# First constants by another queue, PSUM homes for the first column, unsplit kept hops, and another last normalisation in a two-layer graph kernel

## The diff under test

- Head: W_q, W_k, W_msg, b_msg and gate_bias are loaded on ScalarE's queue ahead of its adjacency loads, with a semaphore of their own; the other constants go behind the first half chunk on SP's queue. The first column's messages go to `lg[0]` and its keys to `lg[1]` instead of `hop_ps`; the keys no longer wait for the messages' transposes. The broadcast of the vectors moves to `acc`, behind all that.
- Tail: seven blocks of hops are kept back instead of eight, so four more tiles fall into range 7; none of the kept hops is split. The part of y that they need whole goes through DRAM (`y_late`). The steps of the last range's first-layer result are scheduled earlier.
- End: for the last column, VectorE scales the rows and adds the bias straight from PSUM, in two halves; ScalarE takes the square root (its table loaded ahead by a one-column activation), VectorE the reciprocal; each of the two normalises half, and two queues store it.

```diff
-KEPT_BACK = 8
+KEPT_BACK = 7
...
-        if t.v in SPLIT_V and t.col < NC - 1:
+        if t.v in SPLIT_V and not kept:
...
-LAST = dict(MID, relu=3, rows=4, rows_rd=4, stat1=5, inv1=5, norm1a=7, norm1b=7, gamma=8, affine=9, stat2=10, inv2=10,
-            norm2a=12, norm2b=12, ya=13, yb=13, x1=13, yt0=15, yadd0=15, yt1=15, yadd1=16)
+LAST = dict(MID, upd=2, relu=2, rows=3, rows_rd=3, stat1=4, inv1=4, norm1a=5, norm1b=5, gamma=5, affine=5, stat2=9, inv2=9,
+            norm2a=10, norm2b=10, ya=11, yb=11, x1=11, yt0=14, yadd0=15, yt1=14, yadd1=15)
...
+            for dst, src in ((w_q, W_q), (w_k, W_k), (w_msg, W_msg)):
+                act.dma_start(dst[:, :], src).then_inc(first_in, DMA)
+            act.dma_start(bm_col[:, :], b_msg.rearrange("(d o) -> d o", o=1)).then_inc(first_in, DMA)
+            act.dma_start(gb_col[:, :], gate_bias.rearrange("(a b) -> a b", b=1).to_broadcast([P, 1])
+                          ).then_inc(first_in, DMA)
             for n in range(NAT):
                 load_chunk(act, n, (2, 3))
-            act.wait_ge(const_in, 12 * DMA)
...
-            pe.wait_ge(const_in, 12 * DMA)
             pe.wait_ge(made, 5)
-            nc.tensor.matmul(lg[0][:, 0:3 * D], ones_row, vec_rows, start=True, stop=True).then_inc(vec_ps, 1)
+            pe.wait_ge(first_in, 5 * DMA)
...
             m_columns(0)
-            m_rows(0)
             pe.wait_ge(wg_rd, 1)
             k_columns(0)
-            pe.wait_ge(vec_done, 1)
+            m_rows(0)
+            pe.wait_ge(const_in, 7 * DMA)
+            nc.tensor.matmul(acc[:, 0:3 * D], ones_row, vec_rows, start=True, stop=True).then_inc(vec_ps, 1)
             logits(0)
...
+            def load_late():
+                sp.wait_ge(yl_kept, DMA)
+                sp.wait_ge(hop_done, max(last_use(f) for f in range(len(fused_loads)) if f % 2 == late) + 1)
+                sp.dma_start(y_f[late][:, :], yl_dram).then_inc(yl_in, DMA)
...
+            def last_root():
+                act.wait_ge(var3, NC)
+                nc.scalar.activation(root[:, 0:KT], mv[:, :, 1], ACT.Sqrt, bias=eps_col[:, :]).then_inc(sd_rd, 1)
+
+            def last_norm():
+                act.wait_ge(inv3, NC)
+                act.wait_ge(out_done[1], A * DMA * (NC // 2 - 1))
+                normalise(f_o[1], f_t[1], HALVES[0]).then_inc(o_rd, 1)
+                act.wait_ge(o_late, 1)
+                store_half(act, 1)
...
+            def last_rows():
+                t = f_t[1]
+                dve.wait_ge(o_rd, NC - 2)
+                for half in range(2):
+                    dve.wait_ge(z_ps, NC + half)
+                    for k in HALVES[half]:
+                        nc.vector.scalar_tensor_tensor(out=t[:, tile_at(k)], in0=lg[1][:, tile_at(k)],
+                                                       scalar=dinv[:, (NC - 1) * KT + k:(NC - 1) * KT + k + 1],
+                                                       in1=vec_all[:, 2, :], op0=ALU.mult, op1=ALU.add)
...
+                nc.vector.scalar_tensor_tensor(out=t, in0=t, scalar=0.0, in1=f_res[1], op0=ALU.max, op1=ALU.add)
...
+                moments(t).then_inc(var3, 1)
...
+                nc.vector.reciprocal(rs[:, 0:KT], root[:, 0:KT]).then_inc(rs_rd, 1)
+                dve.wait_ge(rs_rd, 1)
+                nc.vector.scalar_tensor_tensor(out=nmr[:, :], in0=mv[:, :, 0], scalar=-1.0, in1=rs[:, 0:KT],
+                                               op0=ALU.mult, op1=ALU.mult).then_inc(inv3, 1)
...
+                for k in HALVES[1]:
+                    last = nc.vector.tensor_scalar(f_o[1][:, tile_at(k)], t[:, tile_at(k)], rs[:, k:k + 1], nmr[:, k:k + 1],
+                                                   ALU.mult, ALU.add)
```

More of the change, by code:

```diff
@@ L116, in add_chunk, with hop @@
         self.chunks.append(Chunk(block, col, buf, len(older), len(self.tiles)))
-    def hop(self, t, step, bank):
+    def hop(self, t, step, bank, kept=False):
         t.hop = len(self.hops)
@@ L163, in add_tail @@
             for b, col, v in units[n:n + 2]:
-                self.hop(self.tile(b, col, v, True, step), step, b % 2)
+                self.hop(self.tile(b, col, v, True, step), step, b % 2, kept=True)
         for _ in range(12):
@@ L182, in build @@
     ys_dram = nc.dram_tensor("y_split", (NC, P, CW), F32, kind="Internal").ap()
+    yl_dram = nc.dram_tensor("y_late", (P, CW // 2), F32, kind="Internal").ap()
     ctx = ExitStack()
@@ L216, in build @@
         nmr = sb("nmr", [P, KT])
+        warm = sb("warm", [P, 1])
         stats = sb("stats", [P, KT, 6])
@@ L234, in build @@
             "const_in", "made", "vec_ps", "vec_done", "wt_ps", "wt_rd", "wg_ps", "wg_rd")
+        first_in, yl_kept, yl_in, sd_rd, rs_rd, o_late = sems("first_in", "yl_kept", "yl_in", "sd_rd", "rs_rd", "o_late")
         nat_in = sems(*(f"nat_in{n}" for n in range(NAT)))
@@ L317, in build @@
         fused_loads = [(rg, c) for rg in range(NC) for c in range(rg - 1)]
+        late = fused_loads.index((NC - 1, NC - 4)) % 2
         def y_of(t):
@@ L323, in y_of, with y_whole @@
             return 2
+        def y_whole(t, slot):
+            if t.col == NC - 1:
+                return y_rows[:, tile_at(2 * t.v + slot)]
+            if t.v in SPLIT_V:
+                return y_f[late][:, tile_at(t.v - 1 + slot)]
+            return y_f[y_of(t)][:, tile_at(t.v + slot)]
         def last_use(f):
@@ L327, in last_use, with store_half @@
             return max(t.hop for t in gates[rg * RANGE:(rg + 1) * RANGE] if t.col == c)
+        def store_half(eng, half):
+            for a in range(A):
+                first = (NC - 1) * CW + a * (CW // A) + half * (CW // A // 2)
+                dst = out[first:first + CW // A // 2, :].rearrange("(k r) d -> r k d", r=BLK)
+                src = by_slot(f_o[1][a * BLK:(a + 1) * BLK, :])[:, half * KT // 2:(half + 1) * KT // 2, :]
+                eng.dma_start(dst, src).then_inc(out_done[1], DMA)
         @block.sync
@@ L379, in _ @@
             load_x(0)
-            for dst, src in ((w_msg, W_msg), (w_q, W_q), (w_k, W_k), (w_1, W1),
-                             (w_ut, W_upd[0:D, :]), (w_ub, W_upd[D:2 * D, :])):
+            load_chunk(sp, 0, (0, 1))
+            for dst, src in ((w_1, W1), (w_ut, W_upd[0:D, :]), (w_ub, W_upd[D:2 * D, :])):
                 sp.dma_start(dst[:, :], src).then_inc(const_in, DMA)
[L383 to L386, removed]
+            sp.dma_start(bu_col[:, :], b_upd.rearrange("(d o) -> d o", o=1)).then_inc(const_in, DMA)
             for n, src in enumerate((ln_gamma, ln_beta, b1)):
@@ L389, in _ @@
                              ).then_inc(const_in, DMA)
-            load_chunk(sp, 0, (0, 1))
             load_x(1)
@@ L408, in _ @@
                         load_y(f)
+                if step == (NC - 1) * RANGE + 2 * V * (NC - 2) + 4:
+                    load_late()
                 if (c := at_mid("cols", step)) is not None:
@@ L413, in _ @@
                 if (c := at_fin("out", step)) is not None:
-                    store_out(c)
-            for p in range(2):
-                sp.wait_ge(out_done[p], A * DMA * NC // 2)
+                    if c < NC - 1:
+                        store_out(c)
+                    else:
+                        sp.wait_ge(o_rd, NC)
+                        store_half(sp, 0)
+            sp.wait_ge(out_done[0], A * DMA * (NC // 2))
+            sp.wait_ge(out_done[1], A * DMA * (NC // 2 + 1))
         @block.gpsimd
@@ L454, in add_beta @@
             def add_beta(c):
+                pool.wait_ge(vec_done, 1)
                 pool.wait_ge(xres_in, A * DMA * (c + 1))
@@ L523, in add_bias @@
                 nc.gpsimd.tensor_tensor(t, t, vec_all[:, 2:3, :].to_broadcast([P, KT, D]), ALU.add).then_inc(zb_rd, 1)
-            pool.wait_ge(vec_done, 1)
             q_lo(0)
@@ L550, in _ @@
                     y_low(c)
-                if (c := at_fin("bias", step)) is not None:
+                if (c := at_fin("bias", step)) is not None and c < NC - 1:
                     add_bias(c)
-                if (c := at_fin("inv", step)) is not None:
+                if (c := at_fin("inv", step)) is not None and c < NC - 1:
                     invert3(c)
@@ L588, in keep_y @@
                 act.dma_start(ys_dram[c], y_s[2][:, :, :].rearrange("p a b -> p (a b)").bitcast(F32)).then_inc(y_kept, DMA)
+                if c == NC - 2:
+                    act.dma_start(pairs(yl_dram), units(y_rows, 1)).then_inc(yl_kept, DMA)
             def next_chunk(t):
@@ L599, in m_columns @@
                 act.wait_ge(qlo_rd, c)
-                nc.scalar.activation(p_mT, hop_ps[:, :], ACT.Identity, bias=bm_col[:, :]).then_inc(mt_rd, 1)
+                nc.scalar.activation(p_mT, (lg[0] if c == 0 else hop_ps)[:, :], ACT.Identity, bias=bm_col[:, :]).then_inc(mt_rd, 1)
             def q_hi(c):
@@ L611, in k_hi @@
                 act.wait_ge(k_kept[c % 2], DMA * (c // 2))
-                nc.scalar.activation(k_sb[c % 2][:, 0, :], hop_ps[:, :], ACT.Copy).then_inc(khi_rd, 1)
```

(67 more changed lines are left out.)

## The computation

```python
# layer 0
messages = x @ W_msg + b_msg
q, k = messages @ W_q, messages @ W_k
gates = sigmoid(q @ k.T / sqrt(128) + gate_bias) * adj * adj
updated = relu(concat([x, gates @ messages], 1) @ W_upd + b_upd)
x = layernorm(x + (layernorm(updated) * ln_gamma + ln_beta))
# layer 1
a_hat = adj + eye(8192)
d = rsqrt(a_hat.sum(-1))
h = (a_hat * d[:, None] * d[None, :]) @ x
x = layernorm(x + relu(h @ W1 + b1))
```

## The kernel as it stood

| what | value |
|---|---|
| median of 3 runs | 2660.08 us (2659.32 to 2660.44) |
| the profiled execution | 2661.26 us, span 2659.4 us |
| PE busy | 2549.5 us, 96% of the span |
| POOL busy | 1999.1 us, 75% |
| DVE, ACT busy | 1715.3 us, 1441.8 us |
| PE busy and DMA share, 2380 to 2400 us | 20.00 of 20 us, 0.93 |
| PE busy and DMA share, 2480 to 2500 us | 16.33 of 20 us, 0.75 |
| PE busy and DMA share, 2500 to 2520 us | 20.00 of 20 us, 1.10 |
| PE busy and DMA share, 2580 to 2600 us | 15.69 of 20 us, 1.11 |

### Profiler output for the unedited kernel

How to read it: one execution, slowest core, us unless ns; L and a number is a source line. 1 busy time by engine, 2 the same in 40 slices (tenths; PEclk the granted TensorE clock), 3 DMA queues, 4 the chain that set the end, 5 groups by cost and what they waited for, 6 DMA issues and landing times. The chain is left out here.

```text
span 2659.4 us, 26094 instructions
## 1 busy us (share of the span) xinstructions
PE 2549.5 (96%) x8262; PEld 1527.3 (57%) x8262; DVE 1715.3 (65%) x1881; ACT 1441.8 (54%) x1642; POOL 1999.1 (75%) x1680
## 2 busy tenths in 40 slices
PE   6999999899999999999999999999999999999995
PEld 3555655565666566656665566655656556665442
DVE  4776786567757766676667566565656555566675
ACT  4666675466556655674457544465444465544232
POOL 3777698679878888698868878688778598886433
PEclk9999999999999999999999999999999999999897
DMA  9999999789989997997789889897888977877995
GB/s 252 268 257 264 229 240 249 187 195 222 255 217 215 246 240 187 224 249 238 203 223 213 207 221 236 216 215 185 216 222 217 217 177 178 236 173 204 258 274 122
DMA packets 494687, 588.29 MB, mean 221 GB/s; under 512 B 18387, under 2 KB 453334, under 8 KB 494550
## 3 DMA queue, kind: packets, MB, share of 16 engines
q10 hardware_dynamic: 241472, 314.87, 46.6%
q1 hardware_dynamic: 253078, 271.75, 42.1%
HBM read 548.54 MB, written 38.01 MB: 221 GB/s over the span
## 5 line engine op out<-in xcount | busy, mean ns | idle before, releaser
L963 DVE TENSOR_TENSOR sq<-lg,sq 128x1024 f32<-128x1024 f32 x512 | 624.6, 1220 | 795.4 <-ACT lg L622 795.2
L801 PE MATMUL lg<-q_sb,k_sb 128*128 128x512 f32 x3072 | 994.3, 459 | 15.6 <-DVE sq L963 12.9
L956 DVE STREAM_TRANSPOSE adjT<-nat 128x1024 f32<-128x1024 f32 x800 | 960.0, 1224 | 31.3 <-DMA nat<-in_adj 28.4
L816 PE MATMUL acc<-sq,m_sb 128*128 128x512 f32 x2048 | 969.0, 596 | 0.0
L622 ACT ACTIVATE lg<-lg,gb_col 128x1024 f32<-128x1024 f32 x512 | 555.2, 1084 | 689.7 <-PE lg L801 672.7
L801 PEld LDWEIGHTS lg<-q_sb,k_sb 128*128 128x128 f32 x3072 | 579.4, 189 | 359.2 <-issue 231.3
L451 POOL TENSOR_TENSOR adj_lo<-adjT,adj_hi 128x1024 fp32r<-128x1024 f32 x224 | 530.7, 2376 | 248.3 <-ACT adj_hi L629 247.7
L445 POOL TENSOR_TENSOR degp<-degp,adjT 128x512 f32<-128x512 f32 x496 | 637.3, 1285 | 54.5 <-DVE adjT L956 13.3
L447 POOL TENSOR_TENSOR degp<-degp,adjT 128x512 f32<-128x512 f32 x496 | 636.5, 1283 | 38.9
L816 PEld LDWEIGHTS acc<-sq,m_sb 128*128 128x128 f32 x2048 | 387.5, 191 | 346.7 <-issue 312.5
L618 ACT ACTIVATE sq<-adjT 128x1024 f32<-128x1024 f32 x512 | 537.6, 1050 | 87.9 <-DVE adjT L956 79.0
(11 more groups left out here) (93 smaller groups left out, 705.7 us busy)
## 6 DMA issues: line engine op xcount, KB each, us to landing
nat<-in_adj ACTq DMA_DIRECT2D x400, 512.0 KB, 9.7
nat<-in_adj SPq DMA_DIRECT2D x400, 512.0 KB, 7.7
k_sb<-k_split ACTq DMA_DIRECT2D x56, 1024.0 KB, 10.2
m_sb<-messages ACTq DMA_DIRECT2D x56, 512.0 KB, 11.8
y_s<-y_split SPq DMA_DIRECT2D x21, 512.0 KB, 10.6
k_split<-k_sb SPq DMA_DIRECT2D x8, 1024.0 KB, 9.0
q_split<-sT SPq DMA_DIRECT2D x14, 512.0 KB, 10.6
q_sb<-q_split ACTq DMA_DIRECT2D x14, 512.0 KB, 11.0
```

Source lines behind the costliest of these rows:

```text
L801: last = nc.tensor.matmul(lg[g % 2][:, bank(slot)], k_sb[j % 2][:, kp, tile_at(2 * t.v + slot)], q_sb[:, qp, bank(h)], start=(kp == 0 and ...
L816: last = nc.tensor.matmul(acc[:, bank(h)], m_sb[j % 2][:, tile_at(2 * t.v + slot)], sq[g % SQR][:, bank(slot)], start=(at in (0, V) and sl ...
L956: nc.vector.transpose(adjT[t.n % RING][:, :].rearrange("p (k c s) -> p k c s", k=2, s=BLK), nat[ch.buf][:, :, 2 * t.v * BLK:(2 * t.v + 2) ...
L963: nc.vector.tensor_tensor(sq[g % SQR][:, :], lg[g % 2][:, :], sq[g % SQR][:, :], ALU.mult).then_inc(gated, 1)
```

## On the chip

New time over old: 0.993, so faster.

The changed kernel took 2643.51 us (median of 6 runs, 2637.41 to 2645.74) against 2660.9 us for the kernel before beside it (6 runs, 2659.32 to 2663.13): 17.4 us less, a ratio of 0.993 with a 95% interval of 0.9917 to 0.9943. The forecast was 2628 us, 2619 to 2640: the direction was right, the size was not.

A forecast was written before the change was run, and what follows sets the result against it. The prediction took TensorE to bound the kernel's long middle, so savings before its first gate, in the tail's waits and behind its last matmul add directly: head 12 + tail 6 + end 14 = 32 us, giving 2628 us, range 2619 to 2640.

The forecast's parts named there:

- 12 us from the head: Head, before the first gate: about 9 us from an earlier TensorE start plus some 3 us from a shorter chain.
- TensorE's start at 6 us: Head: with five constants ahead of the adjacency, TensorE starts near 6 us instead of 15.46, about 9 us sooner.
- 3 us more for a shorter chain: Head: taking the messages' transposes (1.97 us) and VectorE's copy out of the keys' way saves some 3 us.
- a gain ahead of a range bound by TensorE carries to the end: Behind the head: the 12 us should carry to the end, since the range behind is bound by TensorE.
- The tail: 6 us forecast: Tail: fewer waits and a shorter first-layer chain, against moved tiles and full DMA engines, give 6 us net.
- 9 us of waits for GpSimd's low parts: Tail, kept split hops: some 9 us of waits go, such as 3.26 us for GpSimd's low part.
- four tiles moved into range 7: Tail: four tiles move into range 7, costing about 6 us of TensorE there, and leave the tail.
- not all comes through: Last-column stretch: its DMA engines are full (share 1.10), so part of the tail's gain is lost; no separate size.
- The end: 14 us forecast: From the last column's product to the span's end, 27 us: 14 us go through half rows, one root, normalisation on both engines.
- Newton chain: End, before the change: a Newton chain was said to leave ScalarE idle for 10.72 us; one root replaces it.

## Afterwards

### Why the prediction was wrong: the head

**The main cause.** The kernel became faster through its new ending (14.4 us less when put alone into the kernel before, 95% interval 9 to 20) and its tail (7.6 us less alone, 5 to 11). It stayed at 17.4 us instead of the forecast 32 because the head gave nothing: the first column's work waited for ScalarE, which was in the issue of its adjacency loads until 22.81 us. With the old head and the new tail and ending the kernel took 2641.81 us, with the new head 2644.18 on the same chip, against 2662.64 before.

**The step that failed: 12 us from the head.** The prediction took the landing of the last constant as what the first column waits for, and put TensorE's start at 6 us instead of 15.46 (9 us), with 3 us more for a shorter chain behind it. The constants and `x` did come sooner, though at 11.67 us, not 6: the last one, gate_bias, 0.5 KB, took 8.9 us from its issue to its landing. What failed above all was the next link. The first column's chain passes through ScalarE (the copy of the transposed weights, the bias, the high parts), and ScalarE's own instruction stream issues eight adjacency loads ahead of that. Before, that issue ended at 14.51 us (0.72 + 13.79), just ahead of the constants at 15.46, and so was hidden. With five constants ahead of it, it lasted until 22.81 us and became the wait: 10.59 us of idle TensorE with the inputs of the copy ready. First logits: 35.28 us before, 34.46 after. The profile of the kernel before held the sign: its timeline has the eight issues as one entry of 13.79 us on ScalarE's queue, 1.7 us each on average, and the change put work in front of it.

The Trainium skill ("DMA: Bandwidth & Descriptors", section "Issuing engines are not separate DMA queues") says that issuing from several engines only saves the sequencer's time to initiate a DMA, and that this is usually small beside the DMA itself. For one load the trace agrees: the median issue took 1.97 us, the median load of the first 30 us 16.9 us to land. But single issues took up to 6.63 us, and the eight in a row held ScalarE for 19.60 us.

**Shown by runs.** With ScalarE issuing only its half of the first chunk before the first column's work (SP's queue taking all of the second chunk, ScalarE's halves of the third and fourth coming behind its first gates), its first instruction started at 12.34 us instead of 22.90 and the first logits at 24.68 instead of 34.46, and the kernel took 2636.57 us against 2644.18 for the changed kernel on the same chip. Against the kernel before, the sum's 12 us are 10.6 at the first logits (35.28 to 24.68) if ScalarE is free, and 0.8 as the change was made. That 10.6 is near 12 is in part luck: 3.9 us come from the earlier start (15.46 to 11.60), where 9 were counted, and 6.7 from the shorter chain (19.8 us from the start to the logits, now 13.1), where 3 were.

**A second step was too plain: that a gain ahead of a range bound by TensorE carries to the end.** ScalarE was freed in two ways: with SP's queue issuing all of the second to fourth chunk (2639.04 us), and as just described (2636.57 us). The first of the 512 gate tiles, by the start of VectorE's product, came 9.4 and 9.7 us sooner than in the changed kernel, and gate 60 only 5.1 and 5.4 us. Once it was SP, in the issue of its loads until 37.81 us, with a store behind it that ScalarE waited 5.9 us for; once ScalarE itself, with issues of 5.30 and 4.49 us while the DMA engines were full (share 1.11). This points to the stream of the first chunks, not TensorE, setting the pace for a while behind the head, but that is argued and not shown. Whether some order of loads keeps the other 4 us was not tried. The second of the two was 8.6 us ahead again at gate 470 (2193.16 to 2184.54), so part of its 7.6 us came later, and nothing here says from what.

**The tail: 6 us forecast, 7.6 measured alone, and only in part for the stated reasons.** The prediction counted 9 us of waits for GpSimd's low parts that go, four tiles moved into range 7 at about 6 us, which then leave the tail, and something lost to full DMA engines. In the profiles the four tiles cost 6.1 us in range 7 (the last gate, against gate 470: +8.57 less +2.46), as forecast. From the last gate to the last column's first hop the time fell by 16.9 us, from 81.9 to 65.0. Of these 8.8 are the four waits for low parts, all gone, as forecast. A further 5.4 us or so the prediction did not have: behind the two longer pauses, of 3.26 and 3.67 us, TensorE's granted clock was 0.66 and 0.70 in stretches of 10 us, so it ran partly at 1.2 instead of 2.4 GHz, and an unsplit hop took 3.11 us instead of 1.88. (5.4 is an estimate from the starts of the hops: behind the first pause they took 6.35 us and at the full clock take 3.43, behind the second 5.28 and 2.80.) The profile with the new ending alone, which keeps the old tail, has 0.85 and 0.83 in the two stretches of 20 us from 2460 to 2500 us as well; all six with the new tail have 1.00 there. Only the remaining 2.7 us are the four tiles that left, less what unsplit hops cost more: two took 3.45 us (37.93 us for 22), where an unsplit and a split one took 3.11 at the full clock. So the moved tiles and dearer hops cost 3.4 us net, where the sum had nothing, and the clock covered that. That "not all comes through" holds: the last column's stretch grew from 132.4 to 135.7 us, and VectorE's waits for adjacency loads in it from 7.3 to 12.1 us. 6.1 - 16.9 + 3.3 makes -7.5 us.

**The end: 14 us forecast, 12.9 in the profile, made up otherwise.** From the last product to the end 27.2 us became 14.3; put alone into the kernel before, the ending gave the same 14.3 us stretch. The prediction gave a Newton chain on GpSimd the 10.72 us that ScalarE was idle, but the bias, the residual and the statistics lie in them too. From the end of the statistics to the normalisation it was 4.65 us (2647.43 to 2652.08) and is 1.50 (2634.30 to 2635.80): the root saves 3.15. The largest part is one that the prediction did not name: in the kernel before, the scaling of the last column's rows began 7.05 us after their product (2632.19 to 2639.24), because ScalarE first normalised the column ahead, waiting for GpSimd until 2636.15. VectorE now begins 1.28 us after the product (2627.10 to 2628.38): 5.8 us saved. Scaling and bias in one step save 2.3 us, the normalisation by both engines 1.5. The table load for the root lies far ahead, at 2442.40 us, and costs nothing at the end.

**The sum in the profile of the changed kernel**: gate 470 comes 2.5 us later than before, the four tiles 6.1, the kept stretch -16.9, the last column +3.3, the end -12.9: -18.0 us, and the spans differ by just that (2659.4 - 2641.4 = 18.0). Against the forecast 32 that is the head's 12 us missing, 2.5 lost on the way to gate 470 and 1.1 less at the end, against 1.5 more in the tail.

**What stays open.** The changed kernel is 0.4 us ahead at gate 54 and 2.5 us behind at gate 470. Most of that falls in two stretches: between gates 110 and 130, and between 150 and 170. In the second one, TensorE waited 2.50 us for a low part of GpSimd, and the granted clock of the 10 us around it was 0.83, where the kernel before had 1.00 after a pause of 2.22 us, so part of them ran at 1.2 instead of 2.4 GHz; the row of the kernel after, then that of the kernel before (columns as above: the stretch, busy times of TensorE, its weight loads, VectorE, ScalarE and GpSimd, the granted clock, the DMA share, GB/s):

```profile
650.00:660.00 10.00, 7.50 (x23) 5.11 (x22) 5.21 (x5) 2.38 (x4) 9.48 (x8) 0.83 1.11 192
```

```profile
650.00:660.00 10.00, 8.04 (x27) 5.19 (x28) 5.67 (x6) 4.04 (x5) 9.48 (x7) 1.00 0.88 187
```

The second profile of the changed kernel loses 2.0 us in the same place, again at 0.83, and the one with the old head none. It fits a head whose 0.4 to 2.5 us are lost again by such pauses, but no run separates it from chance: the four profiles with the old head alone start gate 9 up to 2.1 us apart (71.91 to 73.97).

### What to carry to other kernels

An engine that computes and also issues loads is held by the issue: here ScalarE for 19.60 us, with its next inputs ready. Before moving a load to its queue, or ahead of its loads, read how long the entries of that queue last and which instruction stands behind them. A chain's head is only as early as the last of its engines is free, so name for every link what its engine does until then. The end was the same lesson with the other sign: the largest single gain there, 5.8 us, came from rows that no longer stood behind another column's work in ScalarE's stream. And a wait of TensorE can cost more than itself: two pauses of 3.26 and 3.67 us among the kept hops brought about 5.4 us of slower matmuls with them. The short serial ending gave 12.9 of 14 us, while of 9.4 and 9.7 us gained ahead of a full DMA stream 5.1 and 5.4 were left at gate 60.

### What the hardware showed that was not expected

- Issuing one load of 512 KB took 0.46 us for the first ones and up to 6.63 us behind them, and it is the engine's own time: ScalarE did not compute in the meantime at the head (19.60 us for eight issues). That the queue was full by then is how we read it; no run measured what it holds.
- Eight loads on ScalarE's queue took 13.79 us to issue when they came first, and 19.60 us behind five small constants and beside a queue of SP that had taken its first chunk sooner. Which of the two made the difference was not separated.
- One table load took 1.28 us, with the next ScalarE instruction starting at once behind it (22.90 and 24.19 us). The Trainium skill ("ScalarE: Activation LUTs", section "What ACT_TABLE_LOAD costs") gives about 1283 ns for the load, which the trace agrees with, and 1380 ns more for a drain, which does not show in these rows; nor does it at the load for the root, which starts at 2442.40 us, where the instruction ahead ends (2441.79 + 0.60), with the next one at 2443.70.
